# Routing the second feed-forward group by group, with a region of all tokens' size for each expert

### What is the reference?

```
x = x + 0.5 * ffn(layernorm(x))        # 2048 tokens of 128
x = x + attention(layernorm(x))        # 16 heads of 64, causal, K and V from a latent of 128
x = x + 0.5 * ffn(layernorm(x))        # the same weights again

def ffn(x):                            # hidden size 512
    shared = mean over 2 shared experts of gelu(x @ sW1[s] + sb1[s]) @ sW2[s] + sb2[s]
    gates  = x @ rW + rb               # 8 experts
    the 2 largest gates of a token are softmaxed to shares w
    moe    = sum over its 2 experts of w * (gelu(x @ W1[e] + b1[e]) @ W2[e] + b2[e])
    return shared + moe
```

### What does the change do?

Each expert gets a region of 2304 rows in a new tensor `x_regions`, so that a row's place needs the counts of its own expert alone. The tensor (48 pages of 384 rows) is zeroed during the attention by six DMAs, one in each of the pairs 1 to 6. In the last head of the attention the groups 0 and 1 are normalised, gated, counted and scattered as they come; groups 2 and 3 follow among the shared units of the second feed-forward, and the last group's sums are inverted and spread by VectorE and TensorE in place of DMAs. A routed unit reads the page number of its rows from a table. In both feed-forwards the two shared biases are added once, and the low parts of the tokens are split group by group.

```diff
+    PAGES = E * LIMITS                       # LIMITS = 6
+    FILL_ROWS, FILL_TIMES, FILL_COLS = 32, 48, 1548
+    STATS_LAG, TURN_LAG, GATES_LAG, SPLIT_X_LAG = 17, 21, 23, 23
+    CHOOSE_LAG, CHOOSE_2_LAG, COUNT_LAG, PLACE_LAG, PLACE_2_LAG = 24, 25, 26, 27, 28
+    LATE = GROUPS // 2
+        x_regions = nc.dram_tensor("x_regions", [PAGES * UNIT, ROW], F32).ap()
...
 SyncE
+            def fill_regions(part):
+                times = FILL_TIMES // (PAIRS - 2)
+                if part == 0:
+                    sp.wait_ge(constant_parts, 5)
+                rows = x_regions.rearrange("r c -> (r c)").rearrange("(p n k) -> p n k", p=FILL_ROWS, k=FILL_COLS)
+                sp.dma_start(rows[:, part * times:(part + 1) * times, :],
+                             k_rows["B"][2:2 + FILL_ROWS, 0:FILL_COLS].bitcast(F32).rearrange("p (o k) -> p o k", o=1)
+                             .broadcast_to([FILL_ROWS, times, FILL_COLS])).then_inc(regions_filled, 16)
...
                 duplicate("B", 2 * p + 1)
+                if isinstance(p, int) and 1 <= p < PAIRS - 1:
+                    fill_regions(p - 1)
                 spread_inverse(p, 1)
...
-            spread_inverse(PAIRS, -1)
-            copy_rows(1)
             load_units(1)
...
+                    page = sp.value_load(page_u[0:1, i:i + 1], min_val=0, max_val=PAGES - 1)
+                    sp.dma_start(xs[i % XS], x_regions.rearrange("(n r) c -> n r c", r=UNIT)[bass.ds(page, 1)]
+                                 .rearrange("o (a p) c -> p (o a) c", p=P)).then_inc(xs_loaded[i % XS], 16)
...
 GpSimd, after the attention's pieces
-            for g in range(GROUPS):
+            for g in range(LATE):
                 rstd(2, g)
-            scatter_x(1)
+                apply_group(g)
+                copy_group(g)
+            for k in range(TOP):
+                scatter_group(0, k)
+            rstd(2, 2)
+            apply_group(2)
+            scatter_group(1, 0)
+            rstd(2, 3)
+            apply_group(3)
+            copy_group(2)
+            copy_group(3)
+            scatter_group(1, 1)
+            for k in range(TOP):
+                for g in range(LATE, GROUPS):
+                    scatter_group(g, k)
...
 VectorE, among the shared units of the second feed-forward
+            def late_groups(u, ht):
+                if (u, ht) == (0, 0):
+                    last_inverse()
+                if (u, ht) == (0, 2):
+                    last_normalise()
+                if (u, ht) == (1, 0):
+                    return_group(GROUPS - 1)
+                    dve.wait_ge(returned, GROUPS)
+                    stats(2, 3)
+                if (u, ht) == (1, 3):
+                    split_xnT(1, 2)
+                if (u, ht) == (2, 2):
+                    split_xnT(1, 3)
+                if (u, ht) == (2, 3):
+                    choose_first(LATE)
+                if (u, ht) == (3, 1):
+                    choose_second(LATE)
+                if (u, ht) == (4, 0):
+                    place_group(LATE, 0)
+                if (u, ht) == (4, 1):
+                    place_group(LATE, 1)
+                if (u, ht) == (4, 3):
+                    first_units(1)
+                if (u, ht) == (5, 1):
+                    units_places(1)
...
-                sums, bias = yT[:, g * BANK:(g + 1) * BANK], b2T[:, e:e + 1]
+                sums = yT[:, g * BANK:(g + 1) * BANK]
                 if e == 0:
-                    dve.tensor_scalar(sums, y, bias, 0.5 / S, ALU.add, ALU.mult).then_inc(y_added, 1)
+                    dve.tensor_scalar(sums, y, b2T[:, 0:1], 0.5 / S, ALU.add, ALU.mult).then_inc(y_added, 1)
                     return
-                dve.tensor_scalar(product[:, e % 2, :], y, bias, 0.5 / S, ALU.add, ALU.mult).then_inc(weighted, 1)
-                dve.wait_ge(weighted, (f * GROUPS + g) * (S - 1) + e)
                 dve.wait_ge(y_added, n + CR_YA)
-                dve.tensor_tensor(sums, sums, product[:, e % 2, :], ALU.add).then_inc(y_added, 1)
+                dve.scalar_tensor_tensor(out=sums, in0=y, scalar=0.5 / S, in1=sums, op0=ALU.mult, op1=ALU.add)\
+                   .then_inc(y_added, 1)
...
 VectorE, in the last head
+                    if last:
+                        route_group(n)           # stats, copy_group, split_xnT, choose, place, each at its lag
...
             split_prob(PAIRS, -1)
-            stats(2, 0)
-            stats(2, 1)
-            apply(2, 0)
-            invert(PAIRS, -1)
+            dve.wait_ge(returned, GROUPS - 1)
             stats(2, 2)
-            apply(2, 1)
-            apply(2, 2)
-            normalise(PAIRS, -1)
-            add_projected(PAIRS - 1, GROUPS - 1)
-            return_group(GROUPS - 1)
-            dve.wait_ge(returned, GROUPS)
-            stats(2, 3)
-            apply(2, 3)
             ffn(1)
...
 TensorE, among the shared units of the second feed-forward
+                        if u == 0:
+                            spread_last()
+                            last_output()
+                        if u == 1:
+                            turn_group(2)
+                        if u == 2:
+                            gate_group(2)
+                            gate_group(3)
                         second_layer(u - 1)
+                    if f and u == 1:
+                        turn_group(3)
+                    if f and u == 3:
+                        count_group(LATE)
...
-            transpose_xn(2, range(GROUPS - 1))
-            pe.wait_ge(returned, GROUPS - 1)
-            for g in range(GROUPS - 1):
-                gates(1, g)
-            out_project(PAIRS - 1, GROUPS - 1)
-            return_group(GROUPS - 1)
             ffn(1)
```

More of the change, by code:

```diff
@@ L83, in macaron_kernel @@
     PROJ = PIECES + T // BANK
+    UNITS = 2 * GROUPS
     UT = 3
@@ L118, in macaron_kernel @@
     SPLIT_LAG = 1
+    assert FILL_ROWS * FILL_TIMES * FILL_COLS == PAGES * UNIT * ROW and S == 2
     V_SLOTS = [9, 11]
@@ L269, in macaron_kernel, with inv_place, hidden @@
         y_back = w_all
+        ones_row = qk_stage[DH:DH + 1, 1, BANK:BANK + DH]
+        def inv_place(unit):
+            if isinstance(unit, int) and unit >= UNITS * PAIRS - GROUPS and unit % 2:
+                return qk_stage[0:DH, 1, 0:BANK]
+            return inv_all[unit % 2]
+        def hidden(f, u, ht):
+            if f and u == 1:
+                return qk_stage[:, 0, ht * BANK:(ht + 1) * BANK]
+            return hbuf[:, u % 2 * HT + ht, :]
         def proj_bank(k):
@@ L640, in lo_w2, with scatter_x @@
                 pool.tensor_tensor(lo, w2_raw(e), hi.bitcast(F32), ALU.subtract).then_inc(w2_lo_ready, 1)
-            def scatter_x(f):
+            def scatter_x():
                 for k in range(TOP):
-                    pool.wait_ge(placed, 3 * f + 1 + k)
-                    if k == 0 and f == 0:
+                    pool.wait_ge(placed, 1 + k)
+                    if k == 0:
                         pool.wait_ge(x_filled, 16)
-                    if k:
-                        pool.wait_ge(x_rows_ready, 16 * (f + 1))
+                    else:
+                        pool.wait_ge(x_rows_ready, 16)
                     for a in range(TILES):
@@ L651, in scatter_x, with apply_group, copy_group, scatter_group @@
                                                 x_rows[:, a, k, :], None).then_inc(x_scattered, 16)
+            def apply_group(g):
+                if g == 0:
+                    pool.wait_ge(x_scattered, 16 * TOP * TILES)
+                pool.wait_ge(rstd_ready, GROUPS * 2 + g + 1)
+                for t in range(g * GQ, g * GQ + GQ):
+                    ins = pool.tensor_scalar(x_rows[:, t, 0, 0:P], resid[:, t, :], mean_var[:, t, 0:1],
+                                             stat[:, 4, t:t + 1], ALU.subtract, ALU.mult)
+                ins.then_inc(xn_ready, 1)
+            def copy_group(g):
+                tiles = slice(g * GQ, g * GQ + GQ)
+                pool.wait_ge(xn_ready, GROUPS * 2 + g + 1)
+                pool.tensor_copy(x_rows[:, tiles, 1, 0:P], x_rows[:, tiles, 0, 0:P]).then_inc(second_rows, 1)
+            def scatter_group(g, k):
+                if g == 0:
+                    pool.wait_ge(regions_filled, 16 * (PAIRS - 2))
+                pool.wait_ge(group_placed, TOP * min(g, LATE) + k + 1)
+                if k:
+                    pool.wait_ge(second_rows, g + 1)
+                for a in range(g * GQ, g * GQ + GQ):
+                    pool.indirect_dma_start(x_regions, bass.IndirectOffsetOnAxis(place_u[:, k, a:a + 1], 0),
+                                            x_rows[:, a, k, :], None).then_inc(x_scattered, 16)
             def scatter_y(f, i):
@@ L745, in round_w1, with round_group @@
                 act.activation(parts(split_at(e))[0], w1_raw(e), ACT.Copy).then_inc(w1_hi_ready, 1)
-            def ffn(f):
-                copy_xnT(2 * f, rounded=True)
-                act.wait_ge(b1T_ready, 1)
+            def round_group(g):
+                if g < LATE:
```

(229 more changed lines are left out.)

125 lines of the change are left out of this document (62 added, 63 removed).

### Where does the old version spend its time?

How to read it: one execution, slowest core, us unless ns; L and a number is a source line. 1 busy time by engine, 2 the same in 40 slices (tenths; PEclk the granted TensorE clock), 3 DMA queues, 4 the chain that set the end, 5 groups by cost and what they waited for, 6 DMA issues and landing times.

```text
span 1418.8 us, 21057 instructions
## 1 busy us (share of the span) xinstructions
PE 1286.1 (91%) x6262; PEld 929.6 (66%) x6262; DVE 1124.3 (79%) x2503; ACT 1016.6 (72%) x2106; POOL 407.9 (29%) x408
## 2 busy tenths in 40 slices
PE   6979928899999999999999999999999999788992
PEld 5869915566666656666665665666566666577992
DVE  6967756778896987889698788969878896576774
ACT  4858813787878688787867877686887878466881
POOL 5736644311203032030303203030320300145563
PEclk8989957899999999999999999999999999789997
DMA  9789521101011020101102010210201012033883
GB/s 313 255 284 315 198 65 30 45 6 42 15 43 39 9 50 5 42 15 44 39 11 47 6 42 15 44 39 9 49 6 42 10 44 72 8 118 125 264 280 90
DMA packets 81552, 112.59 MB, mean 79 GB/s; under 512 B 24889, under 2 KB 65011, under 8 KB 73234
## 3 DMA queue, kind: packets, MB, share of 16 engines
q1 hardware_dynamic: 75936, 102.81, 24.6%
q0 software_dynamic: 5504, 8.45, 1.7%
HBM read 68.14 MB, written 26.56 MB: 67 GB/s over the span
## 4 chain that ended last, share of the span: by engine, by line
PE 65%; DVE 9%; ACT 8%; issue 7%; DMA 6%; POOL 3%; SPq 1%; POOLq 0%; DVEq 0%; ACTq 0%
PE bank L1541 7%; PE bank L1543 7%; PE bank L1542 7%; PE bank L1471 7%; PE bank L1518 6%; PE bank L1519 6%; PE bank L1444 4%; DMA sums<-raw 3%; DVE w_hi L1204 2%; POOL x_sorted L650 2%; PE bank L1449 2%; ACT w_hi L837 2%; PE bank L1353 2%; PE bank L1278 2%; PE bank L1555 2%
## 5 line engine op out<-in xcount | busy, mean ns | idle before, releaser
L1204 DVE TENSOR_TENSOR w_hi<-hbuf,w_hi 128x512 fp32r<-128x512 f32 (+3 forms) x640 | 419.9, 657 | 97.4 <-ACT w_hi L837 55.1
L835 ACT ACTIVATE hbuf<-bank 128x512 f32<-128x512 f32 (+3 forms) x640 | 343.0, 536 | 212.1 <-PE bank L1519 98.7
L837 ACT ACTIVATE w_hi<-bank 128x512 fp32r<-128x512 f32 (+3 forms) x640 | 340.1, 531 | 0.0
L1141 DVE TENSOR_REDUCE max_part<-bank 128x1 f32<-128x512 f32 x384 | 260.6, 683 | 23.6 <-PE bank L1471 20.0
L1138 DVE CUSTOM_DVE_ANT_0 bank<-bank,mask_qk 128x128 f32<-128x128 f32 (+3 forms) x256 | 125.1, 492 | 33.0 <-PE bank L1471 32.6
L694 POOL TENSOR_TENSOR k_cross_B<-qk_stage,k_rows_B 64x512 fp32r<-64x512 f32 x32 | 42.3, 1321 | 376.2 <-ACT k_rows_B L786 376.0
L1541 PE MATMUL bank<-w_hi,w_lo 128*65 128x512 f32 (+1 forms) x320 | 127.5, 398 | 20.5 <-DVE w_hi L1204 19.4
L1471 PE MATMUL bank<-w_lo,w_hi 65*128 65x512 f32 (+2 forms) x320 | 138.3, 445 | 2.5 <-DVE max_part L1141 1.6
L657 POOL DMA_INDIRECT y_parts<-xn,row_u x108 | 107.8, 998 | 98.5 <-DVE xn L970 74.0
L1518 PE MATMUL bank<-w_hi,w_lo 67*128 67x512 f32 (+1 forms) x320 | 125.1, 391 | 10.0 <-ACT w_hi L837 6.1
L694 POOL TENSOR_TENSOR xnT_lo<-qk_stage,w_lo 64x512 fp32r<-64x512 f32 x32 | 40.9, 1277 | 305.4 <-ACT qk_stage L794 305.1
(11 more groups left out here) (218 smaller groups left out, 2797.0 us busy)
## 6 DMA issues: line engine op xcount, KB each, us to landing
w_hi<-w_split SPq DMA_DIRECT2D x19, 1024.0 KB
w_lo<-w_split SPq DMA_DIRECT2D x19, 1024.0 KB
xnT<-x_sorted SPq DMA_DIRECT2D x36, 193.5 KB
w_split<-split SPq DMA_DIRECT2D x6, 1024.0 KB, 4.6
qk_stage<-in_L_ffn_W SPq DMA_DIRECT2D x16, 256.0 KB, 6.2
qk_stage<-y_parts SPq DMA_DIRECT2D x16, 256.0 KB, 4.7
xnT_lo<-w_lo SPq DMA_DIRECT2D x8, 512.0 KB, 4.9
xnT_hi<-w_hi SPq DMA_DIRECT2D x8, 512.0 KB, 6.6
```

Of the source, the lines that this page charges most:

```text
L835: act.activation(prob[:, n % 2, 0:width], bank[n % 2][:, 0:width], ACT.Exp, scale=SCALE)
L837: act.activation(prob_hi[:, n % 4, 0:width], bank[n % 2][:, 0:width], ACT.Exp, scale=SCALE)\
L1141: dve.reduce_max(max_part[:, i, part:part + 1], src, axis=AX.X).then_inc(mx_read, 1)
L1204: dve.tensor_tensor(prob_lo[:, n % 2, 0:width], prob[:, n % 2, 0:width], prob_hi[:, n % 4, 0:width].bitcast(F32), ALU.subtract).then_inc(p ...
```

### What were the times without the change?

| | |
|---|---|
| median of 3 runs | 1419.39 us (1418.09 to 1421.28) |
| the profiled execution | 1420.73 us, span 1418.8 us |
| PE (TensorE) busy | 1286.1 us, 91% |
| DVE (VectorE) busy | 1124.3 us, 79% |
| ACT (ScalarE) busy | 1016.6 us, 72% |
| POOL (GpSimd) busy | 407.9 us, 29% |
| hardware DMA queue | 75936 packets, 102.81 MB, 24.6% of 16 engines' span |
| HBM written | 26.56 MB |

### Did it help?

The kernel now needs 3.6% more time.

The changed kernel takes 1473.07 us (median of 4 runs, 1468.12 to 1473.98) against 1420.34 us, a ratio of 1.036 with a 95% interval of 1.0341 to 1.0378: 52.7 us slower. The prediction was 1430 us with a range of 1396 to 1452.

What follows compares the result with a forecast made beforehand. The prediction took the chain of waits between attention and routed work as the bound, and VectorE's wait for sums as the zeroing's cost: 1419 - 24 + 30 + 6, about 1430 us, range 1396 to 1452.

Steps and rivals of the forecast that it cites:

- The stall: Middle head pairs: each zeroing transfer delays the 2 KB of sums VectorE awaits, at least 5 us each, 30 us lost.
- The clock: Middle head pairs: TensorE's clock may dip at each zeroing transfer, about 1 us or more each, say 6 us.
- the term for the zeroing: Six zeroing transfers in the middle head pairs: 30 us of waiting plus 6 us of clock dips, 36 us lost.
- The queue's order: Middle head pairs: the queue keeps its order, so the 2 KB of sums waits behind each zeroing transfer, at least 5 us.
- The gain at the seam: Between attention and routed work: 27 us gained, 4 lost to routing in the last head, 1 returned by fewer bias operations.
- The stretch from the end of attention to the routed work: From about 1220: about 55 us of TensorE work, allowed 63, so routed work starts near 1283 instead of 1310.45.
- The routing moved into the last head: Last attention head: routing work inserted on VectorE, ScalarE and TensorE costs perhaps 4 us.
- The way to the other side: Zeroing transfers slip past the small transfer or are absorbed, and the gain between attention and routed work stands whole: 1395 us.

### Why was the prediction right in direction and wrong in size?

**The main cause.** The six transfers that zero the new tensor, each issued just ahead of a small transfer that VectorE waits for, cost everything. Added alone to the kernel before they make it 53.4 us slower, and the whole change 52.7. Issued some 25 us later in each pair, when the next sums are 16 us away, they are nearly free, and the whole change takes 1417.6 us against 1420.0.

**The stall was foreseen; its size was not.** The prediction held that each 1.585 MB transfer stands ahead of a 2 KB transfer of sums that VectorE waits for, 5 us each and 30 in all. That mechanism is shown: with the transfers alone VectorE's idle time ahead of the reciprocal rose from 11.8 to 53.0 us, and with half the bytes to 29.1. But the term was mis-sized: 6.9 us of idle time for each with the transfers alone, 41 in all. The rate was taken from the loads of weights, 288 GB/s at a DMA share of 0.90; during the zeroing the trace shows 200 to 232 GB/s at 0.92 and more. The step from half to full size agrees: 4.0 us more of idle time for 0.79 MB, by estimate 199 GB/s. The trace of the kernel before held a nearer price: its 1 MB duplicates, also copied out of on-chip memory, moved 199 GB/s at a share of 0.97 (644 to 648 us). Why both go slower than weights read from DRAM was not tried.

**The clock.** About 1 us for each dip was allowed, 6 in all. With the transfers alone TensorE was busy for 12.2 us more in the pairs for the same work, 2.0 for each transfer, at a mean granted clock of 0.97 instead of 1.00. In one pair of the changed kernel the clock stood at 0.50 for 10 us, 6 of them with TensorE at work. With transfers of half the size the part of the clock was still 11.2 us. So the term for the zeroing, 36 us, measured 53.4.

**The queue's order is not the whole reason.** The prediction's reason was that one queue keeps its order. Issued from GpSimd's own queue at the same time, the zeroing still left 42.4 us of idle time and 1459.9 us. The sums also stood behind a 1 MB duplicate, and that shared its DMA engines with the zeroing: its second half landed after 12.4 instead of 6.8 us. The time of issue (55.5 us between the two places) counts for far more than the queue (13.2 us).

**The gain at the seam, 24 us net, was the second term that failed.** With the zeroing issued later, the whole change is worth 2.4 us, or about 6 if the 3.5 us by which the attention pairs are still longer are the zeroing's. Of the 42 us between the forecast and the measured change about 17 lie in the term for the zeroing and 22 in this one; both erred to the same side. Two steps of that sum were wrong.

- The stretch from the end of attention to the routed work was put at 63 us; in that kernel it is 63.7. But it was set against a start of routed work at 1310.45, behind a wait of 6.66 us for rows. The trace of before has the first routed layer at 1303.88; that wait is for the fourth unit's rows, TensorE works on the first units during it and is idle for 0.99 us of it, and a wait of 6.10 us is still there afterwards. The stretch itself fell from 82.1 to 63.7 us, by 18.4, where 27 was counted.
- The routing moved into the last head was put at 4 us. That head grew by 12.2 us, with 11.6 us more VectorE work and 5.9 us more of TensorE. VectorE was busy for only 77% of this head before, yet its added work came out almost one for one. This is read from the trace; no kernel took this part away alone.

The rest, by differences of the same trace: the first feed-forward 2.4 us shorter, the pairs 3.5 longer, the routed part 3.2 longer. With -18.4 and +12.2 that is -1.9, the difference of the two spans.

**The way to the other side** named 1395 us if the transfers were absorbed. They nearly can be, 25 us later in the pair; but the time then is 1417.6, since the gain behind it was not there.

### What carries over to other kernels?

Before a bulk transfer is put in a lightly used DMA stretch, list the small transfers that an engine awaits within the bulk's duration: a mean DMA share of 0.13 in the attention pairs says nothing of a 2 KB transfer for which VectorE already waited 2 us. Moving the bulk behind the sums of two more groups removed 55.5 us here, where moving it to another queue removed 13.2. Take the price of a bulk copy from a copy of the same kind: the duplicates at 199 GB/s and not the weights at 288. And work taken from an idle seam into a busy loop is not hidden by an engine's average idle share; charge it in full unless the trace shows where it fits (here 11.6 us more of VectorE's work made that loop 12.2 us longer).

### What was not expected of the hardware?

- A zeroing transfer of 1.585 MB took 9.5 us from issue to landing by itself, and 13.1 us behind the duplicates.
- A reciprocal of 512 values in one partition (1x512) took 3.35 us on VectorE, one of 512 values as 64x8 took 0.18 us.
- The clock's part of a stop did not shrink with the stop: 11.2 us for six stops of about 4 us, 12.2 for six of about 8.
- Normalising tiles of 128x128 took GpSimd 1.05 us a tile (8.3 us for 8).
